# A token loop of a two-layer fusion model on one core: four pieces of work moved to other steps of the turn, and slot numbers written by one addition

## Chip, cores and metric

One Trainium2 chip, one core of it. The metric is device time in microseconds (us) of the whole program, from launch to end; the time shown is the median of three runs. TensorE, VectorE, ScalarE, GpSimd and SyncE are the core's engines; the trace calls them PE (with PEld for its weight loads), DVE, ACT, POOL and SP.

## The reference, cut to what matters

Inputs are 64 images and 64 texts of 128 word numbers. A first layer makes 65 image tokens and 128 text tokens of width 128 for each batch item (193 rows), runs one attention over them, and then a mixture of experts: each row chooses 2 of 64 experts, takes a place in each chosen expert's buffer in the order of the rows, and rows beyond 256 in an expert are dropped. A second layer (a state space block and an 8-expert mixture) follows.

```python
h = _L0_tok_ref(x, W, b, class_token, pos_embed)
h = jnp.concatenate([h, _L0_txt_ref(x_txt, emb_weight, conv_weight)], axis=1)
h = h + _L0_attn_ref(_layernorm(h), ...)       # 8 heads, scalar and point logits, softmax
h = h + _L0_ffn_ref(_layernorm(h), gate_w, w1, w3, w2, sw1, sw3, sw2)
...
scores = sigmoid(xf @ gate_w.T)
top_scores, top_idx = top_k(scores, 2)
top_scores = top_scores / (top_scores.sum(-1, keepdims=True) + 1e-20) * 2.5
oh = one_hot(flat_e, 64)
pos = take_along_axis(cumsum(oh, axis=0), flat_e)[:, 0] - 1
buf = zeros((64, 256, 128)).at[flat_e, pos].set(x_pairs, mode='drop')
shared = silu(xf @ sw1) * (xf @ sw3) @ sw2
```

The change touches the part that ends with the rows written to `buf`, and changes no value of it.

## The kernel before, in words

Four phases follow one another: setup (image patches to tokens), `token_phase`, the 64 experts, and the second layer. The change lies in `token_phase`. It goes through 32 pairs of batch items, one pair a **turn**. A pair is 4 tiles of 97 rows (388 columns turned).

A turn r is a software pipeline of several pairs at once. Each turn has 8 steps, h = 0 to 7, one for each half of the eight heads of the two items. In a step TensorE writes the scores of turn r for that step and, for the next step, the scores from which row maxima are taken (`scores`, L765 and L776); VectorE takes the row minimum of the negated scores (`maxima`, L1188); TensorE turns these (`maxima_turned`, L805); VectorE adds them into q (`maxima_in`, L1197); ScalarE takes the exponential (`probs`, L1043). The scores of a step wait for q of the step before and for the probabilities of the step before that used the same bank.

Between these, every engine does, at steps fixed by hand in its own `body`, work of other pairs:

- pair r+2, *ahead*: one-hot text (`one_hot`, L1158), `embed`, `conv`, `text` (L1165, L1168), patches of the images (GpSimd, L655).
- pair r+1, *front*: `tokens` (TensorE L726 turns the tokens, ScalarE L1003 copies them to `h_sb`), `token_sums` and `statistics` (VectorE L1145, L1151, L1176), the power on GpSimd (`rstd`, L668), `bias` (L1181), `normed` (L1012), projections with their squares (L743, L749), `values` (L754). GpSimd also adds the output bias to the residual (`residual_in`, L662).
- pair r: `weighted_values` (TensorE L818) and `heads` (ScalarE L1049), four times a turn.
- pair r-1, *back*: `heads_normed`, `attention_out`, `residual` (L1211), the sums and variance of h (L1219), the power on GpSimd (`rstd2`, L672).
- pair r-2, *routing*: `bias2` (VectorE L1223), `normed2` (ScalarE L1060, TensorE L851), `router`, `gate_up`, `scored` (L1236), `best`, `best_index`, `chosen`, `shared_out` (TensorE L872, VectorE L1274), `positions`, `slot_rows` (L1287) and `slots` (L1291, L1292, L1294).
- pair r-3, *sending*: `weight_sums` and `weights` on VectorE, and on GpSimd `send_rows`, eight indirect transfers of rows into the expert buffers (L678), each issued and written out by GpSimd itself.

Each engine runs its list strictly in order; semaphores join them. On VectorE a helper `Steps` makes each instruction of a small chain wait for the one before it. Turns 1 to 4 and the last two are written out, the others form a loop of two turns a pass. `slots` writes the slot numbers twice: as `m.slots1` (kept for the last phase) and as `sli` (for the sends):

```python
V.tensor_scalar(m.slots1[...], slf[:, :], float(SLOTS1), None, ALU.add)
step(V.tensor_scalar(sli[:, :], slf[:, :], float(SLOTS1), None, ALU.add), slot_ready, s + 1)
```

Of the kernel before, what the change touches and what calls it, by code (L numbers as in the profile page):

```python
# [49 lines left out]
def constants():  # L50

    parts = {}
    p = np.arange(128)
    parts["ident"] = np.eye(128)
    parts["ones"] = np.ones((128, 128))
    tri = np.zeros((128, ROWS))
    tri[:ROWS] = (np.arange(ROWS)[:, None] < np.arange(ROWS)[None, :])
    parts["tri"] = tri
    rev = np.zeros((128, ROWS))
    rev[:ROWS] = np.eye(ROWS)[::-1]  # L60
    parts["rev"] = rev
    jm = np.zeros((128, 128))
    for n in range(NST):
        jm[n, n + NST] = -1.0
        jm[n + NST, n] = 1.0
    parts["jmat"] = jm
    hsel = np.zeros((128, 2, 128))
    for h in range(HEADS):
        hsel[h, h // 4, 32 * (h % 4):32 * (h % 4) + 32] = 1.0
    parts["hsel"] = hsel.reshape(128, 256)  # L70
    q = p % 32

    parts["row0"] = (q == 0)[:, None]
    parts["row1"] = (q == 1)[:, None]
    parts["row0_max"] = ((q == 0).astype(float) - (q == MAXROW))[:, None]
    parts["rows_s"] = ((q >= 2) & (q < 2 + HD))[:, None]
    parts["rows_p"] = ((q >= 2 + HD) & (q < 2 + HD + NPT))[:, None]
    sel = np.zeros((128, 2, 128))
    for a in p:
        if 2 + HD <= a % 32 < 2 + HD + NPT:  # L80
            sel[a, 0, 32 * (a // 32)] = 1.0
            sel[a, 1, 32 * (a // 32) + 1] = 1.0
    parts["psel"] = sel.reshape(128, 256)
    parts["vocab"] = p[:, None]
    parts["iota64"] = np.tile(np.arange(E1), (128, 1))
    parts["eoff1"] = np.tile(CAP * np.arange(E1) - SLOTS1, (128, 1))
    pad = np.zeros((128, 2, TILES))
    pad[ROWS - 1, :, 1::2] = 1000.0
    parts["padbig"] = pad.reshape(128, 2 * TILES)
    half = (np.arange(128) >= NST).astype(float)  # L90
    ma = np.zeros((128, 128)); ma[0] = 1 - half; ma[1] = half
    mb = np.zeros((128, 128)); mb[0] = half; mb[1] = half - 1
    parts["mask_a"], parts["mask_b"] = ma, mb
    parts["csign"] = (1.0 - 2.0 * (p >= NST))[:, None]
    at, cols = 0, {}
    for k, v in parts.items():
        cols[k] = (at, v.shape[1])
        at += v.shape[1]
    return np.concatenate([np.asarray(v, np.float32) for v in parts.values()], axis=1), cols
# [57 lines left out]
def cview(m, name, rows=128):  # L157
    a, n = CONST_COLS[name]
    return m.cst[0:rows, a:a + n]
# [366 lines left out]
def token_phase(nc, m, d, ctx):  # L526


    with ExitStack() as own:
# [3 lines left out]
        def sem(name):  # L533
            return ctx.enter_context(nc.semaphore(name))
# [50 lines left out]
        s_mm, m_ready, maxT_mm, mq_ready = sem("s_mm"), sem("m_ready"), sem("maxima_turned"), sem("maxima_in_q")  # L585
        st_mm, pt_ready, pv_mm, o_ready = sem("scores_t_mm"), sem("probs_ready"), sem("pv_mm"), sem("o_ready")
        nb_ready, nb2_ready = sem("nb_ready"), sem("nb2_ready")
        otm_mm, on_ready, oT_mm, oT_ready = sem("otm_mm"), sem("on_ready"), sem("oT_mm"), sem("oT_ready")
        ao_mm, h1_ready, var2_ready, rs2_ready = sem("ao_mm"), sem("h1_ready"), sem("var2_ready"), sem("rs2_ready")
        xf_ready, xfT_mm, xfT_ready, rt_mm = sem("xf_ready"), sem("xfT_mm"), sem("xfT_ready"), sem("rt_mm")  # L590
# [51 lines left out]
        def _(pool):  # L642
# [31 lines left out]
            def send_rows(s, xf, sli, scattered):  # L674
                pool.wait_ge(slot_ready, s + 1)
                pool.nop(nofuse=True)
                for n in range(2 * TILES):
                    nc.gpsimd.indirect_dma_start(  # L678
                        out=d["buf1"], out_offset=bass.IndirectOffsetOnAxis(ap=sli[:, n:n + 1], axis=0),
                        in_=xf[:, n % TILES, :], in_offset=None,  # L680
                        bounds_check=SLOTS1 - 1, oob_is_err=False).then_inc(scattered, 16)
# [20 lines left out]
            rstd2(PAIRS)  # L702
            send_rows(PAIRS - 1, xf2[(PAIRS - 1) % 2], sli2[(PAIRS - 1) % 2], scattered[(PAIRS - 1) % 2])
            send_rows(PAIRS, xf2[PAIRS % 2], sli2[PAIRS % 2], scattered[PAIRS % 2])
            for n in range(2):
                pool.wait_ge(scattered[n], SENT * PAIRS // 2)

        @block.tensor
        def _(pe):
# [181 lines left out]
            def body(r, ahead, front, back, routing, sending, parity=None, sent=None):  # L891
# [3 lines left out]
                for h in range(8):  # L895
# [6 lines left out]

                    if h == 0 and back:
                        weighted_values(q, 3, vx2[1 - p])
                    if h == 0 and front:
                        tokens(f)
                    if h == 1 and routing:
                        pe.wait_ge(v_ready, r + 1)
                        router(s)
# [1 line left out]
                        embed(r + 2)  # L911
                    if h == 2 and routing:
                        gate_up(s)
                    if h in (3, 5):
                        weighted_values(r, (h - 3) // 2, vx2[p])
                    if 3 <= h < 7 and front:
                        project(f, h - 3)
                    if h == 4 and routing:
                        shared_out(s)
                    if h == 6 and back:  # L920
                        heads_normed(q, pb)
                    if h == 7 and front:
# [13 lines left out]
                    if h == 2 and front:  # L936
                        if ahead:
                            pe.wait_ge(text_in, r + 3)
                        normed(f)
                    if h == 4 and routing:  # L940
                        positions(s)
                    if h == 5 and back:
# [3 lines left out]
                        heads_back(q, osb2[1 - p], pb)  # L946
                    if 3 <= h < 6 and front:
                        add_squares(f, h - 3)
                    if h == 6 and back:
                        attention_out(q, pb)  # L950
                    if h == 7:
                        weighted_values(r, 2, vx2[p])

# [13 lines left out]
            pe.wait_ge(qk_ready, 8)  # L967
            embed(2)
            maxima_turned(1, 0)
            passes(pe, body)  # L970
            last = PAIRS
            weighted_values(last, 3, vx2[last % 2])
# [18 lines left out]
        def _(act):  # L991
# [84 lines left out]
            def body(r, ahead, front, back, routing, sending, parity=None, sent=None):  # L1076
# [3 lines left out]
                for h in range(8):  # L1080
# [6 lines left out]
                    probs(r, h)  # L1087
                    if h == 0 and back:
                        heads(q, 3, osb2[1 - p])
                    if h == 0 and front:  # L1090
                        tokens(f)
                    if h == 0 and routing:
                        normed2_turned(s)
                    if h == 1 and ahead:
# [2 lines left out]
                        gate(s)  # L1097
                    if h == 2 and front:
                        normed_turned(f)
                    if h in (3, 5):  # L1100
                        heads(r, (h - 3) // 2, osb2[p])
                    if 3 <= h < 7 and front:
                        squares(f, h - 3)
                    if h == 6 and back:
# [3 lines left out]
                    if h == 7 and front:  # L1108
                        projected(f, 3, q_2[1 - p], k_2[1 - p])
                        values(f, vx2[1 - p])  # L1110
                    if h == 7:
                        heads(r, 2, osb2[p])

# [8 lines left out]
                projected(1, k, q_2[1], k_2[1])  # L1122
            values(1, vx2[1])
            conv(2)
            passes(act, body)
            last = PAIRS
            heads(last, 3, osb2[last % 2])
# [11 lines left out]
        def _(dve):  # L1139
# [30 lines left out]
            def token_sums(step, f):  # L1170
                dve.wait_ge(h_sb_ready, f + 1)
                row_sums(step, h_sb, st)
# [113 lines left out]
            def slot_rows(step, s):  # L1286
                step(V.tensor_tensor(ohk[:, :, :, :], ohk[:, :, :, :],  # L1287
                                     apb[:, None, :, :].broadcast_to([ROWS, 2, TILES, E1]), ALU.mult))

            def slots(step, s, sli):  # L1290
                step(V.tensor_reduce(slf[:, :], ohk[:, :, :, :].rearrange("p k j e -> p (k j) e"), AX_X, ALU.add))  # L1291
                V.tensor_scalar(m.slots1[:, bass.ds(s - 1, 1), :].rearrange("p a n -> p (a n)"), slf[:, :],  # L1292
                                float(SLOTS1), None, ALU.add)
                step(V.tensor_scalar(sli[:, :], slf[:, :], float(SLOTS1), None, ALU.add), slot_ready, s + 1)  # L1294

            def body(r, ahead, front, back, routing, sending, parity=None, sent=None):
                p = r % 2 if parity is None else parity
# [3 lines left out]
                routing_step = Steps(dve, own_c, STEPS_C * s)  # L1301
                weight_step = Steps(dve, own_w, STEPS_W * (s - 1))
                for h in range(8):
                    if h == 0 and ahead:
                        one_hot(r + 2)
                    if h == 0 and sending:
                        weight_sums(weight_step, s - 1)
                    if h == 0 and routing:
                        bias2(s)
                    if h == 1 and front:  # L1310
                        token_sums(front_step, f)
                    if h == 2 and ahead:
                        text(r + 2)
                    if h == 2 and front:
                        bias(f)
                    if h == 2 and routing:
                        scored(routing_step, s)
                    if h == 3 and routing:
# [3 lines left out]
                        chosen(routing_step, s)  # L1322
                    if h == 5 and routing:
                        positions(routing_step, s)
                    if h == 6 and back:
                        heads_normed(back_step, q, pb)
                    if h == 7 and back:
# [5 lines left out]
                    elif front:  # L1333
                        maxima(f, 0)

                    if h == 0 and sending:
                        weights(weight_step, s - 1)
                    if h == 1 and front:
                        statistics(front_step, f)
                    if h == 2 and routing:  # L1340
                        best(routing_step, s)
# [50 lines left out]
            statistics2(back_step, last)  # L1392
            positions(step, last - 1)
            slot_rows(step, last - 1)
            slots(step, last - 1, sli2[(last - 1) % 2])
            bias2(last)
            weight_step = Steps(dve, own_w, STEPS_W * (last - 1))
# [8 lines left out]
            hidden(step, last)  # L1406
            positions(step, last)
            slot_rows(step, last)
            slots(step, last, sli2[last % 2])
            shared_out(step, last)  # L1410
            weight_step = Steps(dve, own_w, STEPS_W * last)
# [811 lines left out]
```

## Time and profile before

| what | us |
|---|---|
| median of three runs | 2679.13 (2675.13 to 2679.56) |
| the profiled execution, its own time | 2677.02 |
| its span, first to last instruction | 2675.1 |
| TensorE busy | 2356.3 (88%) |
| VectorE busy | 1849.0 (69%) |
| ScalarE busy | 1043.5 (39%) |
| GpSimd busy | 1594.7 (60%) |

The granted TensorE clock is 0.95 of full speed over the span. In the token loop between 320 and 1200 us it is 1.00. How to read it: busy shares are averages over four phases; what the change is worth must be read from single turns of the token loop, from the order of each engine's instructions and what ended each of its idle stretches.

### The profile page before, as it was taken

The numbers are of one execution on the slowest core, as the hardware profiler recorded it, in microseconds if no ns is written. First come the engines' busy times: TensorE is split into PE (matmuls) and PEld (weight loads), VectorE is DVE, ScalarE is ACT, GpSimd is POOL, SyncE is SP. The second block draws the span as 40 slices with busy tenths as digits, with TensorE's granted clock in tenths as the row PEclk, the third lists the DMA queues.
The fourth block names the chain that finished last, engine by engine and source line by source line (L and its number), as shares of the span: only waits on it lengthen the run. The fifth ranks groups of instructions, "written<-read, shape, count | busy, mean of one in ns | idle before, by whom it ended". The sixth has DMA issues, their size and how long they took to land. (4 is left out here: it accounts for less than half of the span.)

```text
span 2675.1 us, 46263 instructions
## 1 busy us (share of the span) xinstructions
PE 2356.3 (88%) x15022; PEld 1487.8 (56%) x15022; DVE 1849.0 (69%) x5215; ACT 1043.5 (39%) x2180; POOL 1594.7 (60%) x1004
## 2 busy tenths in 40 slices
PE   7877999999898889896471799999999999999998
PEld 6764555555555555554251455555555555555565
DVE  1313677777777777776232788888888888888752
ACT  0004555556556556553130233333333333333332
POOL 0000166666666666667416877877777877778621
PEclk9986999999999999998685799999999999999999
DMA  7930011110000000000570222122221222212211
GB/s 278 361 152 6 5 20 18 18 18 16 15 13 14 11 10 9 9 5 6 154 231 16 64 67 60 48 63 65 66 66 43 63 65 65 66 43 63 62 55 33
DMA packets 175098, 163.27 MB, mean 61 GB/s; under 512 B 114486, under 2 KB 162439, under 8 KB 167482
## 3 DMA queue, kind: packets, MB, share of 16 engines
q1 hardware_dynamic: 49826, 115.06, 12.4%
q0 software_dynamic: 114688, 23.11, 6.1%
q10 hardware_dynamic: 10520, 24.27, 2.3%
q8 instruction: 38, 0.62, 0.1%
q14 instruction: 26, 0.21, 0.0%
HBM read 128.46 MB, written 36.28 MB: 62 GB/s over the span
## 5 line engine op out<-in xcount | busy, mean ns | idle before, releaser
L1701 POOL DMA_INDIRECT s_gathered<-scratch_y,s_slots x256 | 568.1, 2219 | 53.9 <-issue 50.2
L678 POOL DMA_INDIRECT scratch_buf<-xf,slot_i x256 | 553.9, 2164 | 75.8 <-issue 74.8
L1922 ACT ACTIVATE s_silu<-s_gate_ps 128x388 f32<-128x388 f32 x512 | 252.5, 493 | 621.8 <-PE s_gate_ps L1823 621.2
L1823 PE MATMUL s_gate_ps<-s_xgT,tok 128*128 128x388 f32 x1024 | 428.6, 500 | 0.5
L1828 PE MATMUL s_up_ps<-s_x_expert,tok 128*128 128x388 f32 x1024 | 418.0, 490 | 10.7 <-POOL s_x_expert L1710 10.7
L2091 DVE TENSOR_TENSOR s_hidden<-s_silu,s_up_ps 128x388 f32<-128x388 f32 x512 | 281.8, 555 | 206.8 <-PE s_up_ps L1828 188.2
L1836 PE MATMUL s_moe_ps<-s_hidden,wd 128*128 128x388 f32 x1024 | 418.8, 491 | 0.0
L1188 DVE TENSOR_REDUCE minus_maxima<-scores 97x4 f32<-97x772 f32 x256 | 246.8, 964 | 117.5 <-PE scores L765 103.7
L1710 POOL TENSOR_TENSOR s_x_expert<-s_xgT,s_w_all 128x388 f32<-128x388 f32 x256 | 260.5, 1019 | 80.6 <-PE s_up_ps L1828 52.7
L1828 PEld LDWEIGHTS s_up_ps<-s_x_expert,tok 128*128 128x128 f32 x1024 | 194.8, 190 | 150.8 <-POOL s_x_expert L1710 11.9
L776 PE MATMUL scores<-q,k 32*97 32x194 f32 x2048 | 234.7, 346 | 47.9 <-DVE q L1197 36.4
L1836 PEld LDWEIGHTS s_moe_ps<-s_hidden,wd 128*128 128x128 f32 x1024 | 192.4, 190 | 147.3 <-DVE s_hidden L2091 15.3
L1043 ACT ACTIVATE probs<-scores 97x776 f32<-97x776 f32 x256 | 207.7, 811 | 130.0 <-PE scores L776 130.0
L1823 PEld LDWEIGHTS s_gate_ps<-s_xgT,tok 128*128 128x128 f32 x1024 | 178.3, 191 | 108.8 <-DVE s_hidden L2091 17.9
L765 PE MATMUL scores<-k,q 32*97 32x193 f32 x2048 | 234.6, 347 | 0.0
L776 PEld LDWEIGHTS scores<-q,k 32*97 32x97 f32 x2048 | 152.0, 160 | 133.1 <-issue 78.5
L281 PE MATMUL tok_ps<-patches,wtok 128*128 128x256 f32 x608 | 142.9, 397 | 24.0 <-DMA patches<-in_xpat 23.9
L765 PEld LDWEIGHTS scores<-k,q 32*97 32x97 f32 x2048 | 149.8, 161 | 0.3 <-issue 0.3
L1714 POOL TENSOR_TENSOR s_rstd<-s_var,s_nhalf 97x8 f32<-97x8 f32 x32 | 53.6, 1675 | 159.0 <-DVE s_var L1995 159.0
L662 POOL TENSOR_TENSOR hres<-h_sb,bo_all 97x512 f32 (+1 forms) x32 | 40.8, 1274 | 175.3 <-ACT h_sb L1003 175.3
L281 PEld LDWEIGHTS tok_ps<-patches,wtok 128*128 128x128 f32 x608 | 120.3, 200 | 42.7 <-issue 14.5
L672 POOL TENSOR_TENSOR rstd<-var_eps,nhalf 97x4 f32<-97x4 f32 x32 | 33.4, 1044 | 157.4 <-DVE var_eps L1219 157.4
(332 smaller groups left out, 4019.2 us busy)
## 6 DMA issues: line engine op xcount, KB each, us to landing
s_w_all<-scratch_buf SPq DMA_DIRECT2D x32, 1552.0 KB, 6.3
patches<-in_xpat SPq DMA_DIRECT2D x14, 2432.0 KB, 9.4
scratch_buf<-zrow ACTq DMA_DIRECT2D x8, 1024.0 KB, 33.2
x_rows<-scratch_buf SPq DMA_DIRECT2D x16, 512.0 KB, 5.1
scratch_y<-x_out ACTq DMA_DIRECT2D x16, 512.0 KB, 6.7
patches<-in_xpat ACTq DMA_DIRECT2D x2, 2432.0 KB, 16.1
scratch_buf<-xf,slot_i POOLq DMA_INDIRECT x256, 5.2
x_w<-in_w SPq DMA_DIRECT2D x16, 256.0 KB, 6.1
```

Of the source, the lines that this page charges most:

```text
L281: last = T.matmul(tps[n][:, :], lhsT=wtok[:, k, :], rhs=pat[n][:, k, :], start=(k == 0), stop=(k == KCH - 1))
L678: nc.gpsimd.indirect_dma_start(out=d["buf1"], out_offset=bass.IndirectOffsetOnAxis(ap=sli[:, n:n + 1], axis=0), in_=xf[:, n % TILES, :], i ...
L765: last = T.matmul(at[0:ROWS, hh, SEQ * qt:SEQ * qt + SEQ], lhsT=q_[rows, g, c:c + ROWS], rhs=k_[rows, g, HALF * b:HALF * b + SEQ], start=T ...
L776: last = T.matmul(at[0:ROWS, hh, HALF * kt:HALF * kt + HALF], lhsT=k_[rows, g, c:c + ROWS], rhs=q_[rows, g, HALF * b:HALF * b + HALF], sta ...
L1188: V.tensor_reduce(mp[:, e, :, 64 * e + MAXROW:64 * e + 64:32].rearrange("p t h -> p h t"), sview, AX_X, ALU.min).then_inc(m_ready, 1)
L1701: nc.gpsimd.indirect_dma_start(out=ga2[p][:, n, :], out_offset=None, in_=d["y1"], in_offset=bass.IndirectOffsetOnAxis(ap=sl2[p][:, n:n + 1 ...
L1710: nc.gpsimd.tensor_tensor(xe[e % NX][:, :], xgT[p][:, :], wB[p][:, e, :], ALU.mult).then_inc(xe_ready, 1)
L1823: T.matmul(g_ps[c][:, 0:COLS], lhsT=m.tok[:, at:at + 128], rhs=xgT[p][:, :], start=True, stop=True).then_inc(gate_mm, 1)
L1828: T.matmul(u_ps[c][:, 0:COLS], lhsT=m.tok[:, at:at + 128], rhs=xe[e % NX][:, :], start=True, stop=True).then_inc(up_mm, 1)
L1836: x = T.matmul(y_ps[:, 0:COLS], lhsT=m.wd[:, e, c, :], rhs=hh[k % 4][:, :], start=(k == 0), stop=(k == CHUNKS - 1))
L1922: A.activation(sg[k % 2][:, :], g_ps[k % 2][:, 0:COLS], ACT.Silu).then_inc(sg_ready, 1)
L2091: V.tensor_tensor(hh[k % 4][:, :], sg[k % 2][:, :], u_ps[k % 2][:, 0:COLS], ALU.mult).then_inc(h_ready, 1)
```

## The change

TensorE and ScalarE turn and copy the tokens of pair r+2 at the end of turn r (step 7) instead of those of r+1 in step 0; pair 2's are done ahead of the loop. On VectorE the token sums go from step 1 to step 0, ahead of `bias2`, and `statistics` with them; one-hot, weight sums and weights go to step 1, all ahead of the maximum; `bias` goes ahead of `text`; the slot sums go ahead of the maximum of step 6. On TensorE the first weighted values go from step 3 to the end of step 2, the shared output from step 4 to the end of step 3. Slot numbers are written once by VectorE, as a sum with a tile of constants, and copied to `m.slots1` by GpSimd ahead of the sends.

```diff
@@ constants
+    parts["slots1"] = np.full((128, 2 * TILES), float(SLOTS1))
@@ GpSimd, send_rows
                 pool.nop(nofuse=True)
+                nc.gpsimd.tensor_copy(m.slots1[:, bass.ds(s - 1, 1), :].rearrange("p a n -> p (a n)"), sli[:, :]
+                                      ).then_inc(slots_kept, 1)
                 for n in range(2 * TILES):
...
+            pool.wait_ge(slots_kept, PAIRS)
@@ TensorE, body
-                    if h == 0 and front:
-                        tokens(f)
...
-                    if h in (3, 5):
-                        weighted_values(r, (h - 3) // 2, vx2[p])
+                    if h == 5:
+                        weighted_values(r, 1, vx2[p])
                     if 3 <= h < 7 and front:
                         project(f, h - 3)
-                    if h == 4 and routing:
-                        shared_out(s)
...
                         normed(f)
+                    if h == 2:
+                        weighted_values(r, 0, vx2[p])
...
                     if 3 <= h < 6 and front:
                         add_squares(f, h - 3)
+                    if h == 3 and routing:
+                        shared_out(s)
...
+                    if h == 7 and ahead:
+                        tokens(r + 2)
                     if h == 7:
                         weighted_values(r, 2, vx2[p])
...
             maxima_turned(1, 0)
+            tokens(2)
             passes(pe, body)
@@ ScalarE, body
-                    if h == 0 and front:
-                        tokens(f)
...
-                    if h in (3, 5):
-                        heads(r, (h - 3) // 2, osb2[p])
+                    if h in (2, 5):
+                        heads(r, h // 5, osb2[p])
...
                         values(f, vx2[1 - p])
+                    if h == 7 and ahead:
+                        tokens(r + 2)
...
             conv(2)
+            tokens(2)
             passes(act, body)
@@ VectorE
+            def slot_sums(step, s):
+                step(V.tensor_reduce(slf[:, :], ohk[:, :, :, :].rearrange("p k j e -> p (k j) e"), AX_X, ALU.add))
+
             def slots(step, s, sli):
-                step(V.tensor_reduce(slf[:, :], ohk[:, :, :, :].rearrange("p k j e -> p (k j) e"), AX_X, ALU.add))
-                V.tensor_scalar(m.slots1[:, bass.ds(s - 1, 1), :].rearrange("p a n -> p (a n)"), slf[:, :],
-                                float(SLOTS1), None, ALU.add)
-                step(V.tensor_scalar(sli[:, :], slf[:, :], float(SLOTS1), None, ALU.add), slot_ready, s + 1)
+                step(V.tensor_tensor(sli[:, :], slf[:, :], cview(m, "slots1", ROWS), ALU.add), slot_ready, s + 1)
@@ VectorE, body
-                    if h == 0 and ahead:
-                        one_hot(r + 2)
-                    if h == 0 and sending:
-                        weight_sums(weight_step, s - 1)
+                    if h == 0 and front:
+                        token_sums(front_step, f)
                     if h == 0 and routing:
                         bias2(s)
-                    if h == 1 and front:
-                        token_sums(front_step, f)
+                    if h == 1 and ahead:
+                        one_hot(r + 2)
+                    if h == 1 and sending:
+                        weight_sums(weight_step, s - 1)
+                        weights(weight_step, s - 1)
+                    if h == 2 and front:
+                        bias(f)
                     if h == 2 and ahead:
                         text(r + 2)
-                    if h == 2 and front:
-                        bias(f)
...
+                    if h == 6 and routing:
+                        slot_sums(routing_step, s)
...
                     elif front:
                         maxima(f, 0)
-                    if h == 0 and sending:
-                        weights(weight_step, s - 1)
-                    if h == 1 and front:
+                    if h == 0 and front:
                         statistics(front_step, f)
```

After the loop, `slot_sums` stands ahead of `slots` for the last two pairs.

## Rows read from the trace of the kernel before

**Rows 1.** The page's busy tenths in 40 equal slices of the span: TensorE.
```profile
PE   7877999999898889896471799999999999999998
```

**Rows 2.** Timeline of TensorE, one turn; start us, us, engine, line, instruction, idle before.
```profile
741.96 0.41 PE L776 MATMUL scores<-q,k 32*97 32x194 f32 x2 [0.27 <-ACT probs L1043]
...
745.37 0.41 PE L776 MATMUL scores<-q,k 32*97 32x194 f32 x2 [0.51 <-DVE q L1197]
...
752.96 0.41 PE L776 MATMUL scores<-q,k 32*97 32x194 f32 x2
...
754.55 1.04 PE L872 MATMUL work<-sw,hidden 128*97 128x128 f32 x8
...
759.46 0.92 PE L743 MATMUL work<-xT,wq 128*128 128x388 f32 x2
...
762.01 0.41 PE L776 MATMUL scores<-q,k 32*97 32x194 f32 x2
...
766.55 0.41 PE L776 MATMUL scores<-q,k 32*97 32x194 f32 x2 [0.61 <-DVE q L1197]
...
769.09 0.39 PE L805 MATMUL scores<-cst,minus_maxima 97*128 97x97 f32 x2
...
770.20 0.41 PE L776 MATMUL scores<-q,k 32*97 32x194 f32 x2
...
771.84 0.68 PE L726 MATMUL work<-cst,hT 128*97 128x128 f32 x4
...
773.49 0.41 PE L776 MATMUL scores<-q,k 32*97 32x194 f32 x2
...
835.58 0.68 PE L726 MATMUL work<-cst,hT 128*97 128x128 f32 x4
```

**Rows 3.** Timeline of VectorE in the same turn; columns as above.
```profile
744.74 0.17 DVE L1176 TENSOR_SCALAR var_eps<-meanvar 97x4 f32<-97x4 f32 x1
...
745.82 0.29 DVE L1168 TENSOR_SCALAR hT<-conv 128x256 f32<-128x256 f32 x1
...
746.27 0.29 DVE L1236 TENSOR_SCALAR neg_inv_score<-router_exp 97x256 f32<-97x256 f32 x1
...
764.71 1.18 DVE L1292 TENSOR_SCALAR slots<-slot_f 97x8 f32 x1
...
766.34 0.69 DVE L1211 TENSOR_TENSOR h<-hres,work 97x512 f32<-97x512 f32 x1
...
770.76 0.16 DVE L1223 SCALAR_TENSOR_TENSOR minus_mean<-meanvar,rstd 97x4 f32<-97x4 f32 x1
...
771.21 0.97 DVE L1188 TENSOR_REDUCE minus_maxima<-scores 97x4 f32<-97x772 f32 x1 [0.28 <-PE scores L765]
...
774.12 0.87 DVE L1145 BATCH_NORM_STATS2 stats<-h_sb 97x6 f32<-97x128 f32 x4 [0.97 <-ACT h_sb L1003]
```

**Rows 4.** Timeline of GpSimd and VectorE: two sends and additions of VectorE beside them.
```profile
349.23 2.15 POOL L678 DMA_INDIRECT scratch_buf<-xf,slot_i  x1 [0.30 <-issue]
...
349.91 1.47 DVE L1292 TENSOR_SCALAR slots<-slot_f 97x8 int32<-97x8 f32 x1
...
1221.24 2.15 POOL L678 DMA_INDIRECT scratch_buf<-xf,slot_i  x1 [0.30 <-issue]
...
1221.60 0.28 DVE L1236 TENSOR_SCALAR neg_inv_score<-router_exp 97x256 f32<-97x256 f32 x1
```

**Rows 5.** GpSimd's copy of slot numbers in the last phase; ns min, median, max.
```profile
L1695 POOL COPY s_slots<-slots x32: 180/181/203, 1389.2 to 2488.0; 97x8 int32 x26, 97x8 int32<-97x8 int32 x6
```

**Rows 6.** Timeline of ScalarE in the turn of rows 2.
```profile
771.04 1.65 ACT L1060 ACTIVATE xf<-h,minus_mean,rstd 97x128 f32<-97x128 f32 x4 [0.37 <-DVE minus_mean L1223]
...
773.51 0.58 ACT L1003 ACTIVATE h_sb<-work 97x512 f32<-97x512 f32 x1
```

**Rows 7.** Timeline of GpSimd in the turn of rows 2.
```profile
744.99 1.17 POOL L668 TENSOR_TENSOR rstd<-var_eps,nhalf 97x4 f32<-97x4 f32 x1 [1.09 <-DVE var_eps L1176]
...
746.48 2.24 POOL L678 DMA_INDIRECT scratch_buf<-xf,slot_i  x1 [0.21 <-issue]
```

More of the change, by code:

```diff
@@ L587, in token_phase @@
         nb_ready, nb2_ready = sem("nb_ready"), sem("nb2_ready")
+        slots_kept = sem("slots_kept")
         otm_mm, on_ready, oT_mm, oT_ready = sem("otm_mm"), sem("on_ready"), sem("oT_mm"), sem("oT_ready")
@@ L1394, in _ @@
             slot_rows(step, last - 1)
+            slot_sums(step, last - 1)
             slots(step, last - 1, sli2[(last - 1) % 2])
@@ L1408, in _ @@
             slot_rows(step, last)
+            slot_sums(step, last)
             slots(step, last, sli2[last % 2])
```

## The prediction

> **What bounds the kernel now.** First the page's slices of TensorE: the token loop lies in slices 5 to 18 of 40, where TensorE is eight or nine tenths busy [rows 1]. TensorE's own order is therefore the clock of the loop; a microsecond that it does not idle is a microsecond of the kernel. Two turnings of the tokens 63.74 us and two turns apart give 31.87 us a turn [rows 2], and the loop has 32 turns. Next the TensorE rows of one turn. Step h begins where its scores begin; call that Th. The steps are T1 741.96, T2 745.37, T4 752.96, T6 762.01, T7 766.55, next T0 770.20 and next T1 773.49 [rows 2]. Brackets say where TensorE stood: 0.51 us ahead of T2 and 0.61 us ahead of T7, both for VectorE's update of q. The odd turns cost 0.44 us more than this one (2 x 31.87 - 31.65 = 32.09).
>
> Then VectorE, ScalarE and GpSimd around these gaps. In step 6 the slot addition of 97x8 elements takes 1.18 us [rows 3]; the small addition for the variance takes 0.17 (the row at 744.74). It is not arithmetic but a wait: in an earlier turn it starts 0.68 us into a GpSimd row send (349.91 against 349.23), lasts 1.47, and ends with the send at 351.38 [rows 4]. VectorE's in-SBUF addition of a constant at 1221.60 starts 0.36 us into a send and runs its plain 0.28 [rows 4]. So the stretch that blocks begins between 0.36 and 0.68 us into a send of 2.15 us and lasts to its end.
>
> **The change, part by part**, worked as a turn in which X is the start of the turned maxima in step 7 (769.09 before, [rows 2]).
>
> *Slot addition.* It becomes one tensor-tensor addition (estimate 0.17 us, from that row), and the sum over 512 elements goes ahead of the maximum, where VectorE waited anyway. VectorE updates q about 1.3 us sooner. TensorE then waits only for its own output projection, so T7 comes at T6 + 3.88 in place of 4.54: **-0.66**. Step 7 gives some back. TensorE has 2.54 us of work before the turned maxima (T7 to X). On VectorE the projection's end (T7 + 0.04) is followed by the residual addition (0.69, the row at 766.34), four sums (0.87 as at 774.12), some 0.2 between them and the maximum (0.97), and 0.06 to TensorE: X = T7 + 2.84, **+0.30**. GpSimd gains a copy of 97x8 integers ahead of the sends; the same copy later in the kernel takes 0.18 us [rows 5]. Its cost lies between 0 (hidden beside TensorE in the loop) and 0.2 us for each of some three groups of sends in the tail, where GpSimd alone is left to work; I take 0.6 for the kernel.
>
> *Tokens.* Before, their transposition stood at 771.84 and covered the wait for the maximum (771.21 + 0.97 = 772.18) [rows 2, 3]. Now it follows X. X to T0 was 1.11, 0.31 for the turned maxima and 0.80 for weighted values; with 0.51 for the tokens T0 = X + 1.62, 0.51 later with the same work, and nothing covers the maximum of step 0 any more. The larger effect is on VectorE. Its bias of the second normalisation started at 770.76, X + 1.67, and released ScalarE's four normalisations at 771.04 (1.65 us) and behind them the probabilities, for which T1 (773.49) waited: 2.73 us from that bias to T1 [rows 2, 3, 6]. Now the token sums are queued ahead of that bias. They wait for the copied tokens: transposition ends X + 0.99, the copy lasts 0.58 [rows 6], so X + 1.62; then 0.87 us of sums [rows 3], about 0.1 between, and the bias starts at X + 2.60, 0.93 late. T1 = X + 2.60 + 2.73 = X + 5.33. T0 to T1 is 3.71 against 3.29 here. In odd turns it was 3.86 and the loop's branch hides under the new wait, so it falls to 3.71 there.
>
> *Sums, weights in step 1.* Before, the token sums (774.12 to 774.99) pushed the maximum of step 1 back. One-hot, weight sums and weights (1.3 us in all) now end before the scores do, and the router no longer waits for the turned rows behind the token copy. T2 = T1 + 3.05 against 3.41 here: **-0.36** (-0.49 in even turns, whose step 1 is 3.54).
>
> *Weighted values and shared output.* The first weighted values (0.80 us of TensorE) go to the end of step 2, the shared output (0.88) to the end of step 3 [rows 2] (the row at 754.55). Step 2 loses its wait for the normalised tokens, since their bias is ready a step earlier. But in steps 3 and 4 only the scores (0.84) and one projection (0.75 with the next behind it, the row at 759.46 of [rows 2]) now stand before the turned maxima, which can come no sooner than 2.05 us after the scores (1.01 to the maximum's start by 771.21 - 770.20, 0.97 for it, 0.06 to TensorE): 0.44 us idle in each. T2 to T4 grows from 7.59 to 7.91, T4 to T6 falls from 9.05 to 8.61.
>
> *Sum without anything new:* 1.62 + 3.71 + 3.05 + 7.91 + 8.61 + 3.88 + 2.84 = 31.62 us from X to X, against a mean of 31.87: -0.25 a turn.
>
> *What moves with it.* The variance of the tokens is ready in step 0 in place of step 1. The power on GpSimd starts 0.25 us after that variance began (744.99 against 744.74) and the first send 1.49 us later [rows 3, 7]. Now: the maximum of step 0 starts at X + 2.7 (behind the bias), the aggregates follow it, and the variance comes at X + 4.03, power X + 4.28, first send X + 5.77 + 0.2 for the copy = X + 5.97, and the second 2.55 later, X + 8.52. Before, the text row of VectorE (745.82) and the scored row (746.27) came just ahead of the first send at 746.48 [rows 3, 7]. T1 to text was 3.86; it is 3.75 without the router's wait, so text runs at X + 9.08 to 9.37 and scored wants X + 9.29. That is 0.56 and 0.77 us into the second send. Scored is the same instruction that ran free at 0.36; the slot addition was held at 0.68. I take scored as held until the send ends (X + 10.67, up to 0.2 more since text delays the send) plus 0.1. The maximum of step 2 stands behind it on VectorE and starts at about X + 11.0, not X + 9.7. TensorE has work until X + 10.7, so the turned maxima, and all behind them, come **+1.3** later. Bounds: 0 if it slips past, 1.5 if text is held as well; 1.3 since the slot rows show a hold to the very end.
>
> A sentence on the rule: the Trainium skill (SBUF — State Buffer, "Who interferes with whom") has the shared ports held by whichever of a GpSimd instruction and a two-port VectorE instruction starts first, "for the whole instruction". The free row at 0.36 speaks against the whole of it here; by the page text and scored would both be held, for about 1.5 us and some 2710 us in all. The same section lets a tensor-tensor addition with two SBUF inputs contend only with a GpSimd instruction that reads SBUF, which would let the new addition through as well.
>
> Turn: 31.62 + 1.3 = 32.9, +1.03. It applies where text, routing and sends meet, turns 4 to 30, 27 turns: +27.8. Turns 1 to 3, 31 and 32 gain about 0.8 together from the earlier parts, the tail pays 0.6. The profiled execution took 2677.0 us (span 2675.1), 2.1 under the median of the runs: 2677.0 + 27.6 = 2704.6, given as **2705 us**. A measurement of this kernel tells about 0.2% (5.4 us) from no change.
>
> **Rivals.**
> - *Scored slips through.* The margin is 0.1 to 0.3 us, and my placing of VectorE against the sends is no better than 0.2. For it: the free row, 0.41 us earlier in a send; against: text itself ends 0.85 us into the send. Then 27 x -0.25 = -6.8, and about -0.2 for the rest: 2670. This is the other side: a price of nothing in place of 1.3, decided where scored starts less than about 0.6 us into the send. Break-even is a hold of 0.25 us a turn.
> - *Held in every second turn*, since loop boundary turns differ by tenths: 2687.
> - *The token sums cost nothing* (tokens copied sooner than I say, so the bias is not late) and nothing is held: 0.9 us a turn more, 2645. Against it: the copy cannot start before the transposition, which follows X.
> - *Gains and losses cancel without a hold*, steps 3, 4 and 0 costing 0.25 more: 2677.
> - *The change does not do what it says*: the tensor-tensor addition is held like the constant addition was. Then 0.66 - 0.30 more a turn on top of my forecast: 2715 or more.
>
> **Chances.** Forecast 0.52; slips through 0.26; every second turn 0.07; token sums free 0.04; cancel 0.08; addition held 0.03. Slower: 0.52 + 0.07 + 0.03 = 0.62; faster: 0.26 + 0.04 = 0.30; same 0.08. The forecast's own range is 2694 to 2714 (hold 1.0 to 1.5). As cases of both signs hold most of the chance, the range of 8 in 10 reaches from 2664 (slips through, 0.2 better a turn) to 2716.
>
> **What would show it.** Right: scored rows of 1.3 to 1.7 us ending with a send in turns 4 to 30; TensorE idle over 1 us before the turned maxima of step 2; slot addition near 0.17; bias of the second normalisation 0.9 us later after X; TensorE idle near 0.5 us before the turned maxima of step 0, and T7 at T6 + 3.9. Wrong: scored near 0.29 us throughout, or the bias starting ahead of the token sums' end.

## The result and the profile after

The changed kernel takes 2750.88 us (2746.62 to 2757.45, 4 runs) against 2677.32 us (four runs of the kernel before): ratio 1.0279, 95% interval 1.0262 to 1.0297. It is slower, as forecast, but by 73.6 us where 27.6 were forecast, and outside the range of 2664 to 2716 us.

The page of the kernel after, its first line of busy times and of the 40 slices TensorE and its granted clock (tenths of full speed):

```profile
PE 2416.4 (88%) x15022; PEld 1529.0 (56%) x15022; DVE 1829.4 (67%) x5183; ACT 1054.1 (38%) x2180; POOL 1601.3 (58%) x1036
...
PE   7978889999999999998382399999999999999998
...
PEclk9986999999899999899686699999999999999999
```

The busy share of TensorE looks better than before [rows 1], nine tenths in almost every slice of the loop. But it is busy 60 us longer (2416.4 against 2356.3) for the same 15022 matmuls. Tenths hide why; the same 800 us of the loop, asked for as one window, show it. Columns: stretch, its length, busy time and count of each engine, granted clock, share of DMA, GB/s. Before:

```profile
400.00:1200.00 800.00, 720.12 (x7472) 458.91 (x7471) 626.65 (x1829) 474.33 (x903) 525.19 (x302) 1.00 0.09 13
```

and after:

```profile
400.00:1200.00 800.00, 723.27 (x6924) 465.39 (x6918) 563.18 (x1674) 448.22 (x835) 494.99 (x304) 0.92 0.08 13
```

548 matmuls fewer in the same time, and a clock of 0.92. It has two levels, 2.4 GHz and half of it, so a mean of 0.92 is 16% of the stretch at 1.2 GHz, on average some 5.5 us a turn. Where those lie, windows of one turn of the kernel after show (step 0 with the end of step 7, step 1, then steps 2 to 7 up to the next X, the start of the turned maxima in step 7), and behind them the first two of the turn that follows, whose second one holds steps 1 and 2:

```profile
523.70:529.27 5.57, 4.22 (x61) 2.69 (x61) 4.54 (x22) 3.59 (x9) 3.44 (x4) 1.00 0.00 0
529.27:533.72 4.45, 4.01 (x28) 3.05 (x28) 1.88 (x6) 1.95 (x5) 3.94 (x4) 0.62 0.16 35
533.72:557.10 23.38, 21.96 (x211) 13.81 (x211) 17.77 (x48) 13.72 (x24) 13.59 (x7) 1.00 0.11 18
...
557.09:562.85 5.76, 4.22 (x60) 2.66 (x61) 4.62 (x22) 3.73 (x10) 3.64 (x5) 1.00 0.00 0
562.85:571.60 8.75, 8.31 (x58) 5.77 (x62) 4.56 (x14) 4.74 (x11) 7.63 (x5) 0.61 0.13 27
```

In the 5.57 us ahead of T1 TensorE worked 4.22 us; step 1 behind it ran at 0.62. In the next turn steps 1 and 2 ran at 0.61, about twice the time at the low level. Every turn between 390 and 1200 us has such a fall, and turns of 33.1 and 35.3 us mostly alternate. The TensorE rows of the first of the two turns, which answer to [rows 2]:

```profile
520.65 0.41 PE L781 MATMUL scores<-q,k 32*97 32x194 f32 x2
...
523.70 0.39 PE L810 MATMUL scores<-cst,minus_maxima 97*128 97x97 f32 x2 [0.42 <-DVE minus_maxima L1197]
...
525.30 0.41 PE L781 MATMUL scores<-q,k 32*97 32x194 f32 x2
...
527.63 0.39 PE L810 MATMUL scores<-cst,minus_maxima 97*128 97x97 f32 x2 [0.62 <-DVE minus_maxima L1197]
...
528.61 0.53 PE L856 MATMUL work<-cst,xf 97*128 97x97 f32 x4 [0.59 <-ACT xf L1068]
...
529.27 0.44 PE L781 MATMUL scores<-q,k 32*97 32x194 f32 x2
...
530.63 1.57 PE L863 MATMUL work<-gatew,xfT 128*97 128x64 f32 x8
531.99 1.12 PE L723 MATMUL work<-onehot,embt 125*128 125x258 f32 x2
...
533.72 0.41 PE L781 MATMUL scores<-q,k 32*97 32x194 f32 x2 [0.44 <-DVE q L1206]
```

Three idles of 0.42, 0.62 and 0.59 us stand in the 6 us ahead of T1. Before, step 0 had less idle, and not the same in both turns of a pass: 0.59 us ahead of the second normalisation and 0.27 ahead of T1 in one, 0.15 in the other, with nothing ahead of the turned maxima of steps 7 and 0.

```profile
741.17 0.52 PE L851 MATMUL work<-cst,xf 97*128 97x97 f32 x4 [0.59 <-ACT xf L1060]
...
772.84 0.52 PE L851 MATMUL work<-cst,xf 97*128 97x97 f32 x4 [0.15 <-ACT xf L1060]
```

All the idle of TensorE from T7 to T1, by windows, is 0.28 and 0.86 us in alternate turns before and 1.76 and 1.96 after. Behind the three idles the router took 1.57 us for 0.87 and the embedding 1.12 for 0.66. The mean turn, router to router over 26 turns, went from 31.88 to 34.34 us.

VectorE, which answers to [rows 3]: the token sums now lead, the bias (L1232) follows, and the slot addition (L1303) takes 0.16 for 1.18.

```profile
518.67 0.16 DVE L1303 TENSOR_TENSOR slot_i<-slot_f,cst 97x8 int32<-97x8 f32 x1
...
525.25 0.87 DVE L1154 BATCH_NORM_STATS2 stats<-h_sb 97x6 f32<-97x128 f32 x4 [0.70 <-ACT h_sb L1011]
526.15 0.55 DVE L1232 SCALAR_TENSOR_TENSOR minus_mean<-meanvar,rstd 97x4 f32<-97x4 f32 x1
...
534.24 0.30 DVE L1177 TENSOR_SCALAR hT<-conv 128x256 f32<-128x256 f32 x1
534.46 0.28 DVE L1245 TENSOR_SCALAR neg_inv_score<-router_exp 97x256 f32<-97x256 f32 x1
```

GpSimd in the same turn, which answers to [rows 7]:

```profile
525.41 1.27 POOL L664 TENSOR_TENSOR hres<-h_sb,bo_all 97x512 f32 x1
...
529.75 2.23 POOL L682 DMA_INDIRECT scratch_buf<-xf,slot_i  x1 [0.21 <-issue]
532.28 2.15 POOL L682 DMA_INDIRECT scratch_buf<-xf,slot_i  x1 [0.30 <-issue]
```

Two things are to be seen. The forecast hold is all but gone: text and scored take 0.30 and 0.28 us, and start 1.96 and 2.18 us behind the start of the second send, at its very end, since a slow step 1 put them 1.4 us later. Over the turns between 400 and 1200 us text takes 0.29 to 0.71 us, with a median of 0.39, and scored never over 0.32. And the bias takes 0.55 us in place of 0.16, ending at 526.70 with GpSimd's residual addition (526.68). In those turns it takes 0.46 to 0.56 us. Before, that addition ran in step 1, away from the bias (770.76):

```profile
774.29 1.27 POOL L662 TENSOR_TENSOR hres<-h_sb,bo_all 97x512 f32 x1 [3.63 <-ACT h_sb L1003]
```

### The profile page after: what moved, and what is told of

It is laid out like the page before. It is cut to its first block and busy times, and to the rows that moved or that the text cites. A ratio compares the mean times of both kernels' runs of the same rounds, so it can differ in the third digit from the quotient of the medians.

```text
span 2744.8 us, 46290 instructions
## 1 busy us (share of the span) xinstructions
PE 2416.4 (88%) x15022; PEld 1529.0 (56%) x15022; DVE 1829.4 (67%) x5183; ACT 1054.1 (38%) x2180; POOL 1601.3 (58%) x1036
## 5 line engine op out<-in xcount | busy, mean ns | idle before, releaser
L781 PE MATMUL scores<-q,k 32*97 32x194 f32 x2048 | 252.9, 368 | 22.1 <-DVE q L1206 13.4
L770 PE MATMUL scores<-k,q 32*97 32x193 f32 x2048 | 252.3, 368 | 0.0
L781 PEld LDWEIGHTS scores<-q,k 32*97 32x97 f32 x2048 | 160.3, 170 | 101.8 <-issue 65.3
L1206 DVE TENSOR_TENSOR q<-q,scores 64x194 f32<-64x194 f32 x256 | 90.7, 354 | 103.9 <-PE scores L810 95.8
L770 PEld LDWEIGHTS scores<-k,q 32*97 32x97 f32 x2048 | 158.9, 170 | 0.3 <-issue 0.3
L810 PE MATMUL scores<-cst,minus_maxima 97*128 97x97 f32 x512 | 100.0, 279 | 58.4 <-DVE minus_maxima L1197 58.2
L810 PEld LDWEIGHTS scores<-cst,minus_maxima 97*128 97x128 f32 x512 | 63.5, 152 | 156.3 <-DVE minus_maxima L1197 128.9
```

The lines of the kernel that those rows point to most:

```text
L770: last = T.matmul(at[0:ROWS, hh, SEQ * qt:SEQ * qt + SEQ], lhsT=q_[rows, g, c:c + ROWS], rhs=k_[rows, g, HALF * b:HALF * b + SEQ], start=T ...
L781: last = T.matmul(at[0:ROWS, hh, HALF * kt:HALF * kt + HALF], lhsT=k_[rows, g, c:c + ROWS], rhs=q_[rows, g, HALF * b:HALF * b + HALF], sta ...
```

## The experiments

The theory after reading both traces: the idles of step 0 make the granted clock fall in every turn, and that, not the waits, is most of the loss; the hold at a send was only displaced by it. The rivals: the waits themselves; or the moves of steps 3 and 4.

**The idle of step 0 filled.** TensorE computes the same weighted values twice in a row:

```diff
                     if h == 0 and back:
-                        weighted_values(q, 3, vx2[1 - p])
+                        weighted_values(q, 3, vx2[1 - p], 2)
...
-                for kt in range(2):
+                for kt in [0, 1] * times:
```

> The kernel after with TensorE's weighted values of step 0 computed twice in a row (0.8 us of matmuls more a turn, same result, where TensorE idled 0.62 and 0.59 us). Clock theory: the idle of step 0 costs by the granted clock that falls behind it (turn 34.15 us, 5 us a turn at the low level). With step 0 filled the clock in 400 to 1200 us goes from 0.92 to 1.00, the turn to 31.6 to 32.3 us and the total to 2670 to 2695, although TensorE does more. Rival, the new waits themselves cost the time and the clock little: TensorE's work grows or hides, the turn stays at 34.1 to 34.9 and the total at 2750 to 2775. If full clock brings the scored instruction into the blocked stretch of a send, as predicted, its row lasts 1.3 us and the turn is 33 us.

Measured: 2719.13 us, ratio 1.0149 (1.0127 to 1.0171). With more work for TensorE the kernel is 32 us faster than the changed one. Its window over the same 800 us:

```profile
400.00:1200.00 800.00, 705.40 (x7535) 449.81 (x7527) 605.90 (x1728) 458.57 (x864) 503.80 (x312) 1.00 0.08 13
```

The clock is 1.00 and step 1 falls from 4.45 to 3.01 us. Steps 3 to 7 and step 0 last the same as in the kernel after, within 0.01 us in the mean, so the added work costs nothing there: the whole gain is in steps 1 and 2. The turn is 33.36 us and the total lies above the 2670 to 2695 expected without a hold. It is the case of the expectation's last sentence (33 us a turn), and the hold is there. GpSimd and VectorE of that kernel:

```profile
566.39 2.15 POOL L682 DMA_INDIRECT scratch_buf<-xf,slot_i  x1 [0.31 <-issue]
```

```profile
567.36 1.30 DVE L1177 TENSOR_SCALAR hT<-conv 128x256 f32<-128x256 f32 x1
568.57 0.27 DVE L1245 TENSOR_SCALAR neg_inv_score<-router_exp 97x256 f32<-97x256 f32 x1
568.97 0.96 DVE L1197 TENSOR_REDUCE minus_maxima<-scores 97x4 f32<-97x772 f32 x1
```

The text row starts 0.97 us into the second send (566.39) and ends 0.12 us behind it. In the loop it takes 1.29 to 1.51 us, scored 0.27 or 0.28. It is text that is held, not scored, and the maximum of step 2 stands behind it. Step 2 takes 5.05 and 4.85 us.

**The hold taken away as well.** Text and scored are written as instructions with a second tensor input, as the slot addition now has one:

```diff
-V.tensor_scalar(hT[...], cv[:, :, :], 0.0, None, ALU.max)
+V.scalar_tensor_tensor(out=hT[...], in0=cv[:, :, :], scalar=0.0, in1=cv[:, :, :], op0=ALU.max, op1=ALU.max)
...
-step(V.tensor_scalar(nu[:, :, :], er[:, :, :], -1.0, -1.0, ALU.mult, ALU.add))
+step(V.scalar_tensor_tensor(out=nu[:, :, :], in0=er[:, :, :], scalar=-1.0, in1=<ones>, op0=ALU.mult, op1=ALU.subtract))
```

> The kernel with step 0 filled, in which the text row (the addition of a constant that lasted 1.31 us there and ended with a send) and the scored row are written as instructions of three operands, as the slot numbers are. Theory: full clock makes the text row meet the second send; that hold costs 1.2 to 1.4 us in step 2. Taken away: text row 0.4 to 0.5 us, step 2 at 3.7 to 3.9 us in place of 5.05 and 4.87, turn 32.0 to 32.2, total 2680 to 2690. Rival (the turned maxima of step 2 wait for something else): step 2 stays near 5, total 2719.

Measured: 2692.98 us, ratio 1.0050 (1.0034 to 1.0067). Every text row takes 424 to 429 ns, so the hold is gone. Step 2 is 4.12 us, the mean turn 32.51 where the filled kernel has 33.36. Taking the hold away was worth 0.85 us a turn. Text was held by 1.0 to 1.2 us beyond its plain 0.29, and both rows are now 0.14 us longer, which makes up the difference. Step 2, turn and total all missed their ranges (3.7 to 3.9, 32.0 to 32.2, 2680 to 2690), the total by 3 us.

**The hold taken away alone**, the same edit in the kernel after, step 0 not filled:

> The kernel after with the text row and the scored row written as instructions of three operands, and step 0 not filled. Theory: with the clock low in step 1 the text row mostly passes between two sends (median 0.38 us), so the hold is no part of the loss; the total stays within 10 us of the kernel after (2740 to 2760) and the clock near 0.92. Rival (the hold is what the kernel after loses its time to): 2700 to 2720.

Measured: 2747.17 us, ratio 1.0262 (1.0247 to 1.0278), clock 0.91 in 400 to 1200 us: no gain that the runs could tell from none. In the kernel after the hold is no part of the loss.

**Idle without any of the change.** The kernel before, with sums of constants (result unused) on VectorE ahead of the bias of step 0, once and then twice:

```diff
                     if h == 0 and routing:
+                        for n in range(2):
+                            V.tensor_reduce(idle[:, 8 * n:8 * n + 8], <97 x 512 constants>, AX_X, ALU.add)
                         bias2(s)
```

> The kernel before with one sum of 512 constants (0.68 us, result unused) on VectorE ahead of the bias of the second normalisation in step 0. It makes the idle of TensorE in step 0 longer by about 0.7 us a turn and adds nothing to TensorE. Clock theory: the granted clock in 400 to 1200 us falls below 1.00 in part of the turns, and the turn grows by more than the 0.7 us of delay. Rival (the idle alone does not lower the clock; something of the moved tokens does): clock 1.00, turn 32.4 to 32.6, total 2692 to 2700.

> The same with two such sums (1.36 us). Clock theory: low stretches in every turn as in the kernel after, turn 33.2 (delay alone) plus 2 to 3 us, total 2760 to 2800. Rival: clock 1.00, turn 33.2, total 2715 to 2722.

One sum: 2694.96 us, 1.0063 (1.0048 to 1.0079); clock 0.99, mean turn 32.58, 0.70 more. Where the clock held, turns take 32.57 and 32.21 us, 0.52 more than before: the delay. The turn and the total are the rival's; the clock did fall, in two places of the 800 us (from 425 and from 493 us), too few to cost what the theory expected. Two sums: 2755.44 us, 1.0291 (1.0275 to 1.0306); mean turn 34.44. Its window over the 800 us has the clock at 0.93:

```profile
400.00:1200.00 800.00, 712.34 (x6884) 455.52 (x6886) 598.70 (x1740) 440.87 (x836) 484.94 (x279) 0.93 0.08 13
```

Windows of one turn of the second kernel in which it fell:

```profile
496.00:499.77 3.77, 2.02 (x22) 1.44 (x22) 2.10 (x6) 2.98 (x8) 0.00 (x0) 1.00 0.09 30
499.77:503.42 3.65, 3.11 (x27) 2.22 (x19) 2.69 (x12) 1.90 (x5) 2.30 (x3) 0.61 0.00 0
503.42:508.42 5.00, 4.81 (x27) 2.90 (x27) 2.77 (x11) 3.00 (x7) 4.49 (x3) 0.60 0.06 7
508.42:531.00 22.58, 21.47 (x234) 13.59 (x234) 17.61 (x49) 11.27 (x19) 14.15 (x8) 1.00 0.11 18
```

It is the pattern of the kernel after: a step 0 with little work, then slow steps behind it. In turns where the clock held, this kernel needs 33.33 and 32.66 us, 33.0 in the mean, so the other 1.4 us of the mean turn came with the falls. Not all of it need be the clock: in 8 of the turns in which it fell the scored row was held by a send as well (1.44 to 1.64 us), which the expectation did not have. The expectation was for a fall in every turn and 2760 to 2800 us; the clock held in some turns, and the total came out 5 us under.

**The order on VectorE.** The kernel after, with the bias ahead of the token sums:

```diff
-                    if h == 0 and front:
-                        token_sums(front_step, f)
                     if h == 0 and routing:
                         bias2(s)
+                    if h == 0 and front:
+                        token_sums(front_step, f)
```

> The kernel after with the bias of the second normalisation ahead of the token sums on VectorE. Theory: that order makes the bias 0.9 us late plus 0.4 us for running beside GpSimd's residual addition; undone, the bias starts at X + 1.7, T0 to T1 falls from 3.97 to about 2.8, two of the three idles of step 0 shrink and the clock stays at 1.00: turn about 30.7 to 31.0, total 2645 to 2660. Rival (the idle ahead of the turned maxima of step 0, 0.62 us, alone lets the clock fall): clock stays near 0.93, turn 33, total 2715.

Measured: 2673.86 us, ratio 0.9980 (0.9965 to 0.9994). Exchanging two neighbours takes back all of the loss; the 0.2% by which it beats the kernel before is hardly more than the interval. Its VectorE rows:

```profile
519.02 0.16 DVE L1232 SCALAR_TENSOR_TENSOR minus_mean<-meanvar,rstd 97x4 f32<-97x4 f32 x1 [0.76 <-POOL rstd L674]
519.10 0.86 DVE L1154 BATCH_NORM_STATS2 stats<-h_sb 97x6 f32<-97x128 f32 x4
```

and TensorE:

```profile
521.10 0.39 PE L810 MATMUL scores<-cst,minus_maxima 97*128 97x97 f32 x2 [0.37 <-DVE minus_maxima L1197]
...
522.01 0.41 PE L781 MATMUL scores<-q,k 32*97 32x194 f32 x2 [0.19 <-DVE q L1206]
```

The bias takes 0.16 again, the wait for the second normalisation is gone, the clock is 1.00. T0 to T1 is 3.27 and 2.99 us, not 2.8, and the mean turn 31.55, not 30.7 to 31.0: in the turns of 3.27 us the token sums now push the maximum of step 0, and steps 1 and 2 (3.39 and 3.64 in the same turn) did not shrink as assumed. The total missed its range by 14 us. TensorE's idle from T7 to T1 is 0.98 and 1.12 us here and 1.14 and 1.34 in the kernel with step 0 filled, both at full clock, against 1.76 and 1.96 in the kernel after.

**Tokens back, and the slots alone.** The kernel after with tokens, sums, one-hot and weight sums at their steps of before; and the kernel before with only the slot numbers changed:

> The kernel after with the tokens, their sums, one-hot and weight sums at the steps of before; slot addition, weighted values and shared output stay changed. Theory (all of the loss comes from the tokens' move): clock 1.00 in the loop, step 7 to T7 gain of 0.66 less 0.30, T2 to T4 as in after: turn 31.2 to 31.7, total 2660 to 2675. Rival (the idles of 0.33 and 0.27 us in steps 3 and 4 lower the clock): clock under 0.97, turn above 32.5, total above 2695.

> The kernel before with the slot numbers alone changed (one tensor-tensor addition, the sum ahead of the maximum, GpSimd's copy). Theory: addition 0.16 us for 1.18, T7 at T6 + 3.87 for 4.54, 0.30 given back in step 7: 0.3 to 0.4 us a turn, total 2665 to 2669, clock as before. Rival (GpSimd's copy and the later sends take it back, or the addition waits like the old one): 2677 or more.

Tokens back: 2678.56 us, 1.0008 (0.9997 to 1.0019), clock 1.00, mean turn 31.93: the clock as the theory had it, the total 4 us above its range. Slots alone: 2670.15 us, 0.9977 (0.9965 to 0.9989), mean turn 31.68. Step 6 falls from 4.54 to 3.86, step 7 with the weighted values grows from 3.65 to 4.17; net 0.2, not 0.3 to 0.4, since the turned maxima of step 7 come 0.51 us later and not 0.30; the total is 1 us above its range. The two kernels differ by the weighted values and the shared output alone: steps 2 and 3 grow from 7.58 to 8.21, steps 4 and 5 shrink from 9.05 to 8.65, and the move costs 0.25 us a turn.

**A version better than both.** The slots alone, and the bias ahead of the weight sums, which go behind the maximum of step 0:

```diff
-                    if h == 0 and sending:
-                        weight_sums(weight_step, s - 1)
                     if h == 0 and routing:
                         bias2(s)
...
                     if h == 0 and sending:
+                        weight_sums(weight_step, s - 1)
                         weights(weight_step, s - 1)
```

> The kernel before with the slot addition changed, and the weight sums behind the maximum of step 0 with the weights, so that the bias of the second normalisation no longer stands behind them. Expected: step 0 of every second turn 3.4 to 3.5 us in place of 3.86, even turns within 0.1; 0.15 to 0.2 us a turn over the kernel with the slots alone: total 2662 to 2667, clock 1.00 in the loop. Rival (ScalarE's own branch sets that step): 2670 as with the slots alone.

Measured: 2664.04 us, ratio 0.9948 (0.9935 to 0.9962). Step 0 is 3.55 and 3.45 us in the two turns of a pass, the mean turn 31.42. The turns whose step 0 was 3.29 pay 0.16 there, where 0.1 was expected, and get more back in step 1 (3.30 for 3.54). Then the weights in step 4, where VectorE waits:

```diff
                     if h == 4 and routing:
                         chosen(routing_step, s)
+                    if h == 4 and sending:
+                        weights(weight_step, s - 1)
...
                         weight_sums(weight_step, s - 1)
-                        weights(weight_step, s - 1)
```

> The kernel with the slots changed and the bias ahead of the weight sums, now with the weights (two small instructions, 0.4 us) in step 4, where VectorE waits. Expected: q of step 0 no longer late (0.37 and 0.42 us of idle ahead of T1), step 0 at 3.3 to 3.4 us, 0.1 to 0.15 us a turn less: total 2658 to 2663. Rival (the maximum of step 4 is pushed back by as much): 2664.

Measured: 2662.02 us, 0.9953 (0.9940 to 0.9967), mean turn 31.42: no difference from the version before it that the intervals could tell. The total is in its range, but not for the reason given: step 0 shrank to 3.40 and 3.21 us and step 1 grew back to 3.41 and 3.54, where 0.1 to 0.15 us a turn were expected to be gained. Both beat the kernel before by 0.5% and the changed one by 3%.

## Why the prediction was right or wrong

The sign was right, in good part by luck: the hold from which the forecast had all of its loss hardly shows in the changed kernel, and without it the forecast was a turn 0.25 us shorter. The size was wrong, and most of the loss came from a cost that the forecast does not have.

The step that failed is the sum itself: it took TensorE's work everywhere at the durations of the rows of before, all of them at full clock, and counted idle only as idle. The text forecast the idles ("TensorE idle near 0.5 us before the turned maxima of step 0", the bias 0.9 us late) and did not ask what they do to the clock. [rows 2] and [rows 3] held nothing of it, as before the loop was at 1.00 throughout. The filled kernel shows the cost: more work, 32 us less. With neither low clock nor hold the turn is 32.51 us; the kernel after has 34.34, so the clock costs about 1.8 us of the 2.46 us a turn, and the moves at full clock the other 0.63 (0.27 us of it may be the longer text and scored rows). The prediction had the moves at -0.25. So a second, smaller part of the sum was short as well: with step 0 filled, at full clock and with the hold, the kernel takes 2719.13 us, 14 more than the 2705 forecast.

The Trainium skill (TensorE: Matmul & The Clock Gate, "A second HAM failure mode: psum-queue depth-cycling") tells of a kernel whose TensorE idles briefly and often between groups of matmuls and whose clock goes back and forth for it. The trace agrees: idles of 0.42, 0.62 and 0.59 us and a fall in each turn.

*The hold at a send* was right in kind and size at full clock, wrong in its row, and missing in the changed kernel. Forecast: steps 2 and 3 at 7.91 + 1.3 = 9.21 us. In the kernel with step 0 filled, at full clock, they take 9.21 and 9.01 us, by the text row and not the scored row: text starts 0.77 and 0.97 us into the send where 0.56 was worked out. With the bias first, at full clock and both rows free, they take 7.80 and 7.84. In the kernel after the slow step 1 moved both rows to the end of the send, and taking the hold away there changed nothing (2747.17). The rival "scored slips through" thus came true for a reason that it did not name, and without its 2670 us.

*The late bias* was right: token sums to 526.12, bias at 526.15, which is X + 2.45 (2.60 forecast). T1 came at X + 5.57, and at X + 5.77 in the other turn of a pass, not + 5.33. In the turn shown, bias to T1 is 3.12 us for 2.73, and the bias itself is 0.39 longer: it ran beside GpSimd's residual addition and ended with it. The residual addition had moved too: its input is ready a step earlier. The prediction priced the new wait and not what the waiting instruction would then meet. The Trainium skill (SBUF — State Buffer, "Who interferes with whom") has a VectorE instruction with two SBUF inputs contend with a GpSimd instruction that reads SBUF. This bias reads two tiles in SBUF, and 0.55 us for 0.16 agrees.

*The slot addition* was right: 0.16 us, T7 at T6 + 3.87 (3.88 forecast), no hold by any send. *Step 7* was 0.21 short: X at T7 + 3.05, not 2.84. *Step 0* was short: 3.97 and 4.16 us, not 3.71 in both turns. *Step 1* was right at full clock: 3.01 us in the filled kernel, 3.05 forecast. *Steps 4 and 5* were right: 8.65 us, 8.61 forecast.

## What to carry to other kernels

- In a loop where TensorE is nine tenths busy, a change that gathers idle into one place can cost more than the idle: here the clock took 1.8 us a turn beside the 0.63 of the moves. Count the idles of the busiest stretch together, and take the granted clock over a window of the loop before the page's tenths.
- More busy time for the same matmuls (2416.4 us against 2356.3 here) is a reason to look at the clock: compare counts in a window of equal length, not shares.
- An instruction queued ahead of the one that another engine needs is the first thing to look at. Exchanging two neighbours on VectorE was worth 77 us here. If useless work makes a kernel faster, the wait that it fills is the one to take away.

## What the runs showed of the hardware

- The fall of the clock is not proportional to idle. One sum more ahead of the bias made step 0 some 0.5 to 0.6 us longer: 0.99 over 400 to 1200 us. Two made it 1.1 to 1.2 us longer: 0.93, and the mean turn 2.56 us longer.
- VectorE's instructions with a constant (text, scored, the old slot addition), SBUF to SBUF, are held by GpSimd's indirect sends only from some point in the send on, then to its end or 0.1 us behind it. All that started up to 0.5 us into a send ran free, and all from 0.67 us on were held. Between these both occur: text at 0.55 us was held (filled kernel, 333.67), scored at 0.61 us ran free (two sums, 1054.69).
- Forms with a second tensor input ran through all sends: 156 to 168 ns for the slots in the kernel after, 424 to 429 ns for text in the kernel without a hold. They are not free beside everything: the bias, of such a form, took 0.46 to 0.56 us for 0.16 beside GpSimd's residual addition.
- Open: which of the idles around step 0 decides, and why the kernel with two sums lost the clock in some turns and not in others: with 1.64 us idle from T7 to T1 it fell in one turn (T1 at 462.94) and held in another (534.02). None of the idles was tried apart.
